# Keeping the state updates' B terms in SBUF, and sharing them between two engines, in a fused Mamba and mixture-of-experts kernel

## The chip, the cores and the metric

The kernel runs on the 8 cores of one Trainium2 chip. Each core takes one batch element (512 tokens of 128 features); the weights are the same on all cores, and the cores do not talk to each other. The metric is the device time in microseconds of the slowest core, as the median of several executions.

## The reference, cut to what matters

```
x = x + layernorm(mamba(layernorm(x)) + layernorm(x))
x = x + layernorm(experts(layernorm(x)))

mamba(xn):                                   # xn: 512 tokens x 128
  xi, z  = split(xn @ W_in)                  # 256 inner channels each
  xc     = silu(causal_conv4(xi) + conv_b)
  dt, B, C = split(xc @ W_xp)                # 8, 16 and 16 columns
  delta  = softplus(dt @ W_dt + dt_bias)
  for each token t, channel d, state n (16 states):
     h[d,n] = h[d,n] * exp(delta[d]*A[d,n]) + (delta[d]*xc[d]) * B[n]
     y[d]   = sum_n h[d,n] * C[n]
  y = (y + xc * D_skip) * silu(z)
  return y @ W_out

experts(x):                                  # 8 experts, weights of the best two of 8 logits
  w = softmax over the top two of (x @ W_router + b_router), 0 elsewhere
  return sum_e w[e] * (relu(x @ W1[e] + b1[e]) @ W2[e] + b2[e])
```

All eight experts are computed for all tokens. The term `(delta*xc) * B[n]` is called the drive below, and `exp(delta*A)` the decay.

## The kernel before, in words

The 512 tokens are four chunks (c = 0 to 3) of 128. The inner channels lie on the 128 partitions in two halves (NH = 2), time runs along the free dimension. The 16 states are handled as eight pairs (p = 0 to 7), so that one instruction covers 2 states x 2 halves x 128 times = 512 elements per partition. For each pair:

- TensorE spreads two rows of B over all partitions with two matmuls of 88 rows (`spread_b`, L840) into one of three PSUM banks `vb`, two pairs ahead of its use.
- VectorE multiplies them by `du` = delta*xc in place in that PSUM bank (`drive`, L1080), and then runs the recurrence as one scan (`scan`, L1094) from the decays `aring` (SBUF, made by ScalarE, L633) and the drives `vb` (PSUM) to `hst` (SBUF). For chunks 1 to 3 it adds the carried state to the first column of the drive (`add_carry`, L1103). Its order is written out: drive of pair i+1, scan of pair i, add_carry of pair i+1.
- GpSimd multiplies the states by C (`product_of`, L531; C comes spread from memory as `cb`), and for about half of the pairs adds the two states (L536).
- TensorE sums the products over the states with transposes into `ypsum` (`sum_states`, L864), which begins with `skip` (L852): `xc` times a diagonal matrix of `D_skip` (`diag`, made by GpSimd, L478), two full matmuls (four instructions) per chunk.

Behind each chunk follows its second half, woven into the next chunk's pairs by hand-written tables of steps (32 steps in a chunk, four in a pair): `gate` on VectorE (L1109), the projection and residual on TensorE, statistics, `x1` and `xf` on VectorE (L1013 to L1124), the router on TensorE (L903), the best two logits on VectorE (`top_two`, L1129 to L1138), the routing on GpSimd (L495 to L510, L514), and then eight experts of two layers each (TensorE L927 and L943, ScalarE L681, VectorE L1153). The first layer writes into two PSUM banks in turn, and in chunk 3 into these and the three `vb` banks. The output bias is a matmul of the routing weights with `b2` over 8 rows (`output_biases`, L911). What is left of chunk 3's experts runs as a tail after the last scan.

Each engine works strictly in the order of its own program; only semaphores connect them. SyncE issues the loads in a fixed order, among them the C rows from memory: `store_c`, then `load_c(c)`, spread over 128 partitions. In the GpSimd program the routing of a chunk (`pool_top`, `pool_mask`) stands ahead of the third product of the next chunk, and `step_input` (`du`, L483) of chunk 1 at step 24 of chunk 0.

Of the kernel before, what the change touches and what calls it, by code (L numbers as in the profile page):

```python
# [63 lines left out]
 'act_soft': 10}  # L64
# [8 lines left out]

# [117 lines left out]
def mamba_moe_kernel(nc, x, ln_g, ln_b, W_in, conv_w, conv_b, W_xp, W_dt, dt_bias, A_log, D_skip,  # L191
# [18 lines left out]
    SPREAD_AHEAD = 2  # L210
    RESIDUAL_AT = 3
    REST = T - P
    FIRST, LAST = 0, NCH - 1

    ctx = ExitStack()
    with ctx:
# [72 lines left out]
        wrT = sb("wrT", [E, T])  # L289
# [4 lines left out]
        c_dram = nc.dram_tensor("c_dram", [NCH, NST, P], F32, kind="Internal").ap()  # L294

# [24 lines left out]
        diag_made, pad_zeroed, idle_zeroed, ones_made = (sem("diag_made"), sem("pad_zeroed"), sem("idle_zeroed"), sem("ones_made"))  # L320
# [8 lines left out]
        c_stored = sem("c_stored")  # L329
        c_loaded = [sem(f"c_loaded{k}") for k in range(CBUF)]  # L330

        b_filled, drive_done, exp_done, scan_done = sem("b_filled"), sem("drive_done"), sem("exp_done"), sem("scan_done")
        a_first_done, carry_done, carry_added = sem("a_first_done"), sem("carry_done"), sem("carry_added")
# [24 lines left out]

        def hidden_bank(c, e):
            ring = hpsum if c < LAST else hpsum + vb_flat  # L360
            return ring[e % len(ring)]
# [20 lines left out]
        def _(sp):  # L382
# [19 lines left out]

            def store_c(g):
# [19 lines left out]
            sp.dma_start(b2s[:, :], b2).then_inc(ffn_loaded, 16)  # L423
# [14 lines left out]
        def _(pool):  # L438
# [36 lines left out]
            def skip_weights():  # L475
                pool.wait_ge(late_copied, 1)
                for h in range(NH):
                    last = pool.tensor_scalar(diag[:, h, :], ident[:, :], late_cols[:, DSC + h:DSC + h + 1], None, ALU.mult)  # L478
                last.then_inc(diag_made, 1)
# [43 lines left out]

            def product_of(c, p):
# [14 lines left out]
            def others(c, s):  # L539
                for k in range(1, NCH):  # L540
                    if STEPS * c + s == STEP_INPUT[k]:
                        step_input(k)
                for k, at in ((c - 2, s + STEPS), (c - 1, s)):
# [22 lines left out]
        def _(act):  # L566
# [174 lines left out]
        def _(pe):  # L741
# [102 lines left out]
            def skip(c):  # L844

                if c == 0:
                    pe.wait_ge(diag_made, 1)
                    pe.wait_ge(xnT_ready, 2)
                else:
                    pe.wait_ge(gated, c)  # L850
                for h in range(NH):
                    pe.matmul(ypsum[:, h * P:(h + 1) * P], xc[:, h, span(c)], diag[:, h, :], start=(h == 0), stop=False,  # L852
                              skip_group_check=True)
# [59 lines left out]
            def layer1(c, e):  # L913
# [3 lines left out]
                if c == LAST and e == 0:  # L917
                    pe.wait_ge(scan_done, NP * NCH)
# [87 lines left out]
        def _(dve):  # L1006
            dve.memset(xnT[:, 0:PAD], 0.0).then_inc(pad_zeroed, 1)
            dve.memset(idle[:, :], 0.0).then_inc(idle_zeroed, 1)
            dve.memset(ones[:, :], 1.0).then_inc(ones_made, 1)

# [41 lines left out]
            def split_xdbl(g):  # L1052
                n = P if g == 0 else REST
# [3 lines left out]
                else:  # L1057
                    dve.wait_ge(xdc_ready, g + 1)
                dve.tensor_copy(xd[:, group(g)], work[0:XR, 0:n]).then_inc(xd_high, 1)
                dve.wait_ge(xd_high, g + 1)  # L1060
                dve.tensor_tensor(xd[LOW_ROW:XR, group(g)], work[LOW_ROW:XR, 0:n],
                                  xd[LOW_ROW:XR, group(g)].bitcast(F32), ALU.subtract).then_inc(xd_ready, 1)
# [7 lines left out]

            def drive(c, p):
                i = NP * c + p
                if p == 0:
# [4 lines left out]
                dve.wait_ge(b_filled, i + 1)  # L1078
                v = vb[i % VB][:, :, :, :]
                dve.tensor_tensor(v, du[:, :, span(c)].unsqueeze(1).broadcast_to([P, 2, NH, P]),  # L1080
                                  v[:, :, NH - 1, :].unsqueeze(2).broadcast_to([P, 2, NH, P]), ALU.mult).then_inc(drive_done, 1)

            def scan(c, p):
# [6 lines left out]
                else:  # L1090
# [4 lines left out]
                                       aring[:, i % RA, :, :, :].rearrange("p s h t -> p (s h t)"), vb_flat[i % VB][:, :], 0.0,  # L1095
                                       ALU.mult, ALU.add).then_inc(scan_done, 1)

            def add_carry(c, p):
                i = NP * c + p
                dve.wait_ge(carry_done, 2 * (c - 1) + (1 if p < CARRY_SPLIT else 2))  # L1100
                dve.wait_ge(drive_done, i + 1)
                v = vb[i % VB][:, :, :, 0]
# [96 lines left out]
            for c in range(NCH):  # L1199
                for p in range(NP):  # L1200
# [3 lines left out]
                    if i < NP * NCH:  # L1204
                        drive(i // NP, i % NP)
# [35 lines left out]
```

## Time and profile before

| | us |
|---|---|
| median of 3 runs (range) | 135.01 (134.81 to 135.51) |
| the profiled execution, its time | 134.7 |
| its span on the slowest core (core 6) | 132.7 |
| TensorE busy | 115.3 (87%), 817 matmul instructions |
| ScalarE busy | 98.5 (74%) |
| VectorE busy | 91.3 (69%) |
| GpSimd busy | 76.0 (57%) |

The time is that of the whole program; the span runs from the first to the last instruction of a core, and some 2 us lie around it. Shares of busy time are means over stages with different limits: setup to about 16 us, chunks 0 and 1 to about 63 us, chunk 2 to 84 us, chunk 3 to 106 us, and the tail.

### The profile page before, as it was taken

What the parts mean: (1) busy time and instruction counts of PE and PEld (TensorE: products, weight loads), DVE (VectorE), ACT (ScalarE), POOL (GpSimd) and SP (SyncE); (2) the same over time, 40 slices, a digit from 0 to 9 for tenths busy, and PEclk for the clock granted to TensorE, in tenths of its full rate; (3) what the DMA queues carried; (4) which work ended last, traced back from release to release, by engine and by line L of the source; (5) the groups of instructions that cost most, each with busy time, mean ns of one, the idle gap of its engine ahead of it and who ended that gap; (6) DMA issues with size and microseconds to landing.
All of it is one profiled execution on the core that took longest, in us unless ns stands there. A gap on an engine that the chain in (4) does not pass through costs nothing.

```text
span 132.7 us, 2645 instructions; the slowest of 8 cores (129.7 to 132.7 us)
## 1 busy us (share of the span) xinstructions
PE 115.3 (87%) x817; PEld 100.3 (76%) x817; DVE 91.3 (69%) x238; ACT 98.5 (74%) x337; POOL 76.0 (57%) x124
## 2 busy tenths in 40 slices
PE   0517989999896989999999999899999899999980
PEld 0306747575565579999989899899999789999970
DVE  2294578276878869998789999969989524242252
ACT  3367799957897489997869999838999427709831
POOL 4027706976295967999708999972898600530000
PEclk9999999999999999999999999999999999999999
DMA  2650288400498979104500000000000000000001
GB/s 70 114 159 0 58 231 213 179 0 10 82 249 238 328 246 382 64 5 123 193 5 2 2 0 20 0 0 5 0 0 5 20 0 2 0 7 0 0 0 40
DMA packets 6397, 10.12 MB, mean 76 GB/s; under 512 B 1528, under 2 KB 3184, under 8 KB 6384
## 3 DMA queue, kind: packets, MB, share of 16 engines
q1 hardware_dynamic: 5964, 9.83, 25.2%
q10 hardware_dynamic: 420, 0.14, 0.4%
q8 instruction: 6, 0.10, 0.3%
q14 instruction: 7, 0.06, 0.2%
HBM read 9.67 MB, written 0.29 MB: 75 GB/s over the span
## 4 chain that ended last, share of the span: by engine, by line
PE 62%; DVE 14%; issue 8%; ACT 6%; POOL 4%; DMA 4%; SPq 1%; DVEq 0%; POOLq 0%
PE opsum L943 15%; PE hpsum L927 13%; PE ypsum L864 7%; DMA xs<-in_L_attn_x 4%; PE work L747 3%; PE hpsum L778 3%; PE vb L840 3%; PE ypsum L943 3%; PE vb L927 3%; DVE vb L1080 2%; DVE hst L1094 2%; PE work L806 2%; DVE stc L1013 2%; PE work L889 1%; PE opsum L795 1%
## 5 line engine op out<-in xcount | busy, mean ns | idle before, releaser
L531 POOL TENSOR_TENSOR pring<-hst,cb 128x512 f32<-128x512 f32 x32 | 40.8, 1276 | 10.3 <-DMA cb<-c_dram 6.7
L633 ACT ACTIVATE aring<-delta,Amat 128x127 f32<-128x127 f32 x128 | 41.0, 396 | 0.0
L1094 DVE TENSOR_TENSOR_SCAN hst<-aring,vb 128x512 f32<-128x512 f32 x32 | 38.8, 1213 | 1.1 <-ACT aring L633 1.1
L681 ACT ACTIVATE hb<-hpsum,b_cols 128x128 f32<-128x128 f32 x112 | 31.6, 380 | 1.4 <-PE hpsum L927 1.0
L927 PE MATMUL hpsum<-xft,w 128*128 128x128 f32 x224 | 30.3, 280 | 0.0
L943 PE MATMUL opsum<-w,hb 128*128 128x128 f32 x224 | 30.1, 278 | 0.1
L943 PEld LDWEIGHTS opsum<-w,hb 128*128 128x128 f32 x224 | 27.2, 192 | 0.4 <-issue 0.2
L927 PEld LDWEIGHTS hpsum<-xft,w 128*128 128x128 f32 x224 | 27.1, 192 | 0.4
L1080 DVE TENSOR_TENSOR vb<-du,vb 128x512 f32<-128x512 f32 x32 | 21.9, 688 | 4.2 <-PE vb L840 3.7
L1153 DVE SCALAR_TENSOR_TENSOR acc<-opsum,wr,acc 128x128 f32<-128x128 f32 x28 | 9.7, 345 | 10.7 <-PE opsum L943 6.8
L864 PE MATMUL ypsum<-ident,pring 128*128 128x128 f32 x100 | 15.8, 276 | 0.0
L840 PE MATMUL vb<-xd,pick 88*128 88x128 f32 x64 | 14.5, 318 | 1.0 <-DVE hst L1094 1.0
L864 PEld LDWEIGHTS ypsum<-ident,pring 128*128 128x128 f32 x100 | 11.6, 141 | 2.6 <-issue 1.4
L840 PEld LDWEIGHTS vb<-xd,pick 88*128 88x128 f32 x64 | 10.6, 212 | 3.1 <-DVE hst L1094 2.4
L536 POOL TENSOR_TENSOR pring<-pring 128x256 f32<-128x256 f32 x14 | 10.2, 729 | 1.1
L495 POOL TENSOR_SCALAR ex<-lg,mx 128x8 f32<-128x8 f32 x4 | 1.4, 348 | 16.4 <-DVE mx L1132 16.4
L778 PE MATMUL hpsum<-xnT,wconv 128*128 128x384 f32 x16 | 7.7, 622 | 0.0
L573 ACT ACTIVATE rsc<-mvc 128x1 f32<-128x1 f32 x8 | 1.6, 205 | 7.0 <-DVE mvc L1018 7.0
L778 PEld LDWEIGHTS hpsum<-xnT,wconv 128*128 128x128 f32 x16 | 3.7, 252 | 1.8 <-issue 0.9
L465 POOL TENSOR_TENSOR wconv<-win,conv_raw 128x128 f32<-128x128 f32 x8 | 3.8, 514 | 1.7 <-DVE xn L1031 1.7
L681 ACT ACTIVATE hb<-vb,b_cols 128x128 f32<-128x128 f32 x16 | 4.4, 374 | 0.5 <-PE opsum L943 0.5
L747 PE MATMUL work<-idle 128*128 128x512 f32 x10 | 4.7, 602 | 0.0
(139 smaller groups left out, 147.9 us busy)
## 6 DMA issues: line engine op xcount, KB each, us to landing
cb<-c_dram SPq DMA_DIRECT2D x8, 512.0 KB, 6.2
w<-in_L_ffn_W SPq DMA_DIRECT2D x2, 1024.0 KB, 9.9
conv_raw<-in_L_attn_conv_w SPq DMA_DIRECT2D x1, 512.0 KB, 5.0
out_x<-xo SPq DMA_DIRECT2D x4, 64.0 KB, 1.5
xs<-in_L_attn_x SPq DMA_DIRECT2D x1, 192.0 KB, 4.8
win<-in_L_attn_W_in ACTq DMA_DIRECT2D x1, 128.0 KB, 2.7
wz<-in_L_attn_W_in SPq DMA_DIRECT2D x1, 128.0 KB, 4.9
wout<-in_L_attn_W_out SPq DMA_DIRECT2D x1, 128.0 KB
```

The costliest lines, as they stand in the source:

```text
L531: pool.tensor_tensor(pring[:, i % RP, :, :, :], hst[:, 2 * p:2 * p + 2, :, :], cb[:, c % CBUF, 2 * p:2 * p + 2, :].unsqueeze(2).broadcast_ ...
L536: pool.tensor_tensor(pring[:, i % RP, 0, :, :], pring[:, i % RP, 0, :, :], pring[:, i % RP, 1, :, :], ALU.add).then_inc(p_ready, 1)
L633: act.activation(aring[:, i % RA, s, h, 1:P], delta[:, h, c * P + 1:(c + 1) * P], ACT.Exp, scale=Amat[:, h, n:n + 1]).then_inc(exp_done, 1)
L681: last = act.activation(hb[:, i % HID, f, :], hidden_bank(c, e)[:, f * P:(f + 1) * P], ACT.Relu, bias=b1_cols[:, u:u + 1])
L778: last = pe.matmul(hpsum[h][:, 0:REST], wconv[:, k, h * P:(h + 1) * P], xnT[:, k + P:k + T], start=(k == 0), stop=(k == TAPS - 1))
L840: last = pe.matmul(vb[i % VB][:, s, NH - 1, :], pick[:, n:n + 1].broadcast_to([XR, P]), xd[:, span(c)], start=True, stop=True)
L864: last = pe.matmul(ypsum[:, h * P:(h + 1) * P], pring[:, i % RP, s, h, :], ident[:, :], is_transpose=True, start=False, stop=(p == NP - 1 ...
L927: last = pe.matmul(hidden_bank(c, e)[:, f * P:(f + 1) * P], w1[:, e, f * P:(f + 1) * P], xft[:, c, :], start=True, stop=True)
L943: last = pe.matmul(bank[:, 0:D], hb[:, (E * c + e) % HID, f, :], w2[:, e, f, :], start=(f == 0), stop=(f == FC - 1))
L1080: dve.tensor_tensor(v, du[:, :, span(c)].unsqueeze(1).broadcast_to([P, 2, NH, P]), v[:, :, NH - 1, :].unsqueeze(2).broadcast_to([P, 2, NH, ...
L1094: dve.tensor_tensor_scan(hst[:, 2 * p:2 * p + 2, :, :].rearrange("p s h t -> p (s h t)"), aring[:, i % RA, :, :, :].rearrange("p s h t -> ...
L1153: dve.scalar_tensor_tensor(out=acc[:, c, :], in0=expert_bank(c, e)[:, 0:D], scalar=wr[:, c, e:e + 1], in1=acc[:, c, :], op0=ALU.mult, op1= ...
```

## The change

B is no longer spread by TensorE for chunks 2 and 3. Its rows go to memory once and come back spread over the partitions into a new SBUF tensor `bb`; the drives of these chunks are written to a ring of three SBUF buffers `dring`, from which the scan reads. Pairs 2 and 5 of both chunks have their drive made by GpSimd, two pairs ahead. The `vb` banks are then free, and the experts' first layer of chunks 1 to 3 goes round five banks. With these go smaller edits: `skip` transposes an `xc` already scaled by `D_skip` on GpSimd (`xcd`); `b2` and the routing weights are padded with zeros to 128 rows; the split of B into two parts covers only chunk 1. None of the step tables changes, but for `pool_skip`.

```diff
+POOL_DRIVES = {2: [0, 0, 1, 0, 0, 1, 0, 0], 3: [0, 0, 1, 0, 0, 1, 0, 0]}
+ 'pool_skip': 27
+    FROM_MEMORY, PARTS, RD = 2, 2, 3          # DRIVE_AHEAD = 2
-        b2s = sb("b2s", [E, D])
+        b2s = sb("b2s", [P, D])
-        diag = sb("diag", [P, NH, P])
+        xcd = sb("xcd", [P, NH, T])
-        xd = sb("xd", [XR, T], F32R)
+        xd = sb("xd", [XR, FROM_MEMORY * P], F32R)
+        bb = sb("bb", [P, NCH - FROM_MEMORY, NST, P])
+        dring = sb("dring", [P, RD, 2, NH, P])
-        wrT = sb("wrT", [E, T])
+        wrT = sb("wrT", [P, T])
+        b_dram = nc.dram_tensor("b_dram", [NCH - FROM_MEMORY, NST, P], F32, kind="Internal").ap()
...
+        def drive_of(c, p):
+            i = NP * c + p
+            return vb[i % VB][:, :, :, :] if c < FROM_MEMORY else dring[:, i % RD, :, :, :]
         def hidden_bank(c, e):
-            ring = hpsum if c < LAST else hpsum + vb_flat
+            ring = hpsum if c == 0 else hpsum + vb_flat
...
SyncE:
+            def store_b(): sp.dma_start(b_dram ..., xdc[RANK:RANK + NST, FROM_MEMORY * P:T] ...).then_inc(b_stored, 16)
+            def load_b(c): ... two loads of half the states, b_dram spread over 128 partitions into bb
             load_w1(0); store_c(1); load_c(1)
+            store_b()
             load_w1(1); load_w2(0)
+            load_b(2)
             load_c(2); load_w2(1)
+            load_b(3)
             load_c(3)
GpSimd:
-            def skip_weights():
+            def skip_input(g):
+                if g == 0: pool.wait_ge(late_copied, 1)
+                pool.wait_ge(xc_ready, NH * (g + 1))
                 for h in range(NH):
-                    last = pool.tensor_scalar(diag[:, h, :], ident[:, :], late_cols[...], None, ALU.mult)
+                    last = pool.tensor_scalar(xcd[:, h, group(g)], xc[:, h, group(g)], late_cols[...], None, ALU.mult)
+            def drive(c, p):
+                i = NP * c + p
+                pool.wait_ge(du_ready, c)
+                pool.wait_ge(b_loaded[c - FROM_MEMORY][p // (NP // PARTS)], 16)
+                if i >= RD: pool.wait_ge(scan_done, i - RD + 1)
+                pool.tensor_tensor(drive_of(c, p), du[...] broadcast, bb[:, c - FROM_MEMORY, 2 * p:2 * p + 2, :] broadcast,
+                                   ALU.mult).then_inc(pool_drive, 1)
+                if c == 0 and s == PREPARE["pool_skip"]: skip_input(1)      # in others()
+                    ahead = NP * c + p + DRIVE_AHEAD                         # ahead of product_of(c, p)
+                    if ahead < NP * NCH and by_pool(ahead // NP, ahead % NP): drive(ahead // NP, ahead % NP)
TensorE:
-                    pe.matmul(ypsum[...], xc[:, h, span(c)], diag[:, h, :], ...)
+                    pe.matmul(ypsum[...], xcd[:, h, span(c)], ident[:, :], is_transpose=True, ...)
-                if c == LAST and e == 0: pe.wait_ge(scan_done, NP * NCH)
+                if c == 1 and e == 0: pe.wait_ge(scan_done, NP * FROM_MEMORY)
-                            if VB <= ahead < NP * NCH:
+                            if VB <= ahead < NP * FROM_MEMORY:
                                 spread_b(ahead // NP, ahead % NP)
VectorE:
+            dve.memset(b2s[:, :], 0.0); dve.memset(wrT[:, :], 0.0)           # at the start
-                n = P if g == 0 else REST
+                n = P if g == 0 else (FROM_MEMORY - 1) * P                   # split_xdbl
-                v = vb[i % VB][:, :, :, :]                                   # drive
+                    b = bb[:, c - FROM_MEMORY, 2 * p:2 * p + 2, :]           # for c >= FROM_MEMORY, after its waits
+                v = drive_of(c, p)
-                                       aring[...], vb_flat[i % VB][:, :], 0.0, ALU.mult, ALU.add)   # scan
+                                       aring[...], drive_of(c, p)..., 0.0, ALU.mult, ALU.add)
+                        if not by_pool(i // NP, i % NP): drive(i // NP, i % NP)
```

## Rows read from the trace of the kernel before

**Rows 1.** Busy time in chunk 2's stretch, core 6 (PE, PEld, DVE, ACT, POOL)

```profile
63.50:84.50 21.00, 20.67 (x180) 20.03 (x178) 19.00 (x52) 18.88 (x74) 15.86 (x25) 1.00 0.08 31
```

**Rows 2.** Chain of waits, chunk 2: start, length, what

```profile
74.61 0.41 PE work L911 x2
75.02 1.09 PE hpsum L927 x8
...
76.54 0.18 PE vb L840 x2
76.72 0.94 PE opsum L943 x8
...
79.00 0.89 PE opsum L943 x8
```

**Rows 3.** Timeline of GpSimd in chunk 2, and VectorE's gate behind it

```profile
69.53 0.35 POOL L495 TENSOR_SCALAR ex<-lg,mx 128x8 f32<-128x8 f32 x1 [3.30 <-DVE mx L1132]
...
77.58 1.28 POOL L531 TENSOR_TENSOR pring<-hst,cb 128x512 f32<-128x512 f32 x1 [0.19 <-DVE hst L1094]
...
82.22 0.22 POOL L490 TENSOR_TENSOR carried<-a_first,hst 128x8 f32<-128x8 f32 x1 [0.19 <-DVE hst L1094]
82.39 1.28 POOL L531 TENSOR_TENSOR pring<-hst,cb 128x512 f32<-128x512 f32 x1
...
84.42 0.42 DVE L1109 TENSOR_TENSOR ygt<-ypsum,gz 128x256 f32<-128x256 f32 x1 [0.26 <-PE ypsum L864]
```

**Rows 4.** The same in chunk 3: its routing, last two products, gate

```profile
91.94 0.35 POOL L495 TENSOR_SCALAR ex<-lg,mx 128x8 f32<-128x8 f32 x1 [3.21 <-DVE mx L1132]
...
102.33 2.62 POOL L531 TENSOR_TENSOR pring<-hst,cb 128x512 f32<-128x512 f32 x2
...
105.83 0.42 DVE L1109 TENSOR_TENSOR ygt<-ypsum,gz 128x256 f32<-128x256 f32 x1
```

**Rows 5.** Groups of instructions: count, busy us, mean ns, idle before

```profile
L531 POOL TENSOR_TENSOR pring<-hst,cb 128x512 f32<-128x512 f32 x32 | 40.8, 1276 | 10.3 <-DMA cb<-c_dram 6.7 <-DVE hst L1094 1.9 <-PE ypsum L864 1.4
L1094 DVE TENSOR_TENSOR_SCAN hst<-aring,vb 128x512 f32<-128x512 f32 x32 | 38.8, 1213 | 1.1 <-ACT aring L633 1.1
L1080 DVE TENSOR_TENSOR vb<-du,vb 128x512 f32<-128x512 f32 x32 | 21.9, 688 | 4.2 <-PE vb L840 3.7 <-POOL du L483 0.3
L536 POOL TENSOR_TENSOR pring<-pring 128x256 f32<-128x256 f32 x14 | 10.2, 729 | 1.1
L478 POOL TENSOR_SCALAR diag<-ident,late_cols 128x128 f32<-128x128 f32 x2 | 1.4, 691 | 0.0
```

**Rows 6.** Timelines where VectorE and GpSimd overlap: three rows of core 1, then core 6

```profile
13.78 0.93 DVE L1068 TENSOR_TENSOR du<-delta,xc 128x128 f32<-128x128 f32 x2 [1.21 <-ACT delta L613]
45.32 1.27 POOL L531 TENSOR_TENSOR pring<-hst,cb 128x512 f32<-128x512 f32 x1
45.83 0.84 DVE L1124 TENSOR_SCALAR xf<-x,mvc,rsc 128x128 f32<-128x128 f32 x1 [0.51 <-ACT rsc L575]
...
14.31 0.55 DVE L1068 TENSOR_TENSOR du<-delta,xc 128x128 f32<-128x128 f32 x2 [1.20 <-ACT delta L613]
79.74 0.34 DVE L1169 SCALAR_TENSOR_TENSOR xo<-acc,rso,x 128x128 f32<-128x128 f32 x1
79.85 1.37 POOL L531 TENSOR_TENSOR pring<-hst,cb 128x512 f32<-128x512 f32 x1
89.43 0.35 DVE L1124 TENSOR_SCALAR xf<-x,mvc,rsc 128x128 f32<-128x128 f32 x1 [0.26 <-ACT rsc L575]
```

**Rows 7.** GpSimd at the end of chunk 0, and the gate of chunk 0

```profile
34.64 0.72 POOL L483 TENSOR_TENSOR du<-delta,xc 128x256 f32<-128x256 f32 x1 [1.45 <-ACT delta L620]
36.45 0.27 POOL L490 TENSOR_TENSOR carried<-a_first,hst 128x24 f32<-128x24 f32 x1 [1.10 <-ACT a_first L640]
...
40.11 0.42 DVE L1109 TENSOR_TENSOR ygt<-ypsum,gz 128x256 f32<-128x256 f32 x1 [1.05 <-PE ypsum L864]
```

**Rows 8.** SyncE's queue: the last C load

```profile
60.60 0.80 SPq L415 DMA_DIRECT2D cb<-c_dram  x2
```

More of the change, by code:

```diff
@@ L328, in mamba_moe_kernel @@
         dt_filled, delta_ready, du_ready = sem("dt_filled"), sem("delta_ready"), sem("du_ready")
-        c_stored = sem("c_stored")
+        c_stored, b_stored = sem("c_stored"), sem("b_stored")
+        b_loaded = [[sem(f"b_loaded{c}{part}") for part in range(PARTS)] for c in range(FROM_MEMORY, NCH)]
         c_loaded = [sem(f"c_loaded{k}") for k in range(CBUF)]
         b_filled, drive_done, exp_done, scan_done = sem("b_filled"), sem("drive_done"), sem("exp_done"), sem("scan_done")
+        pool_drive = sem("pool_drive")
         a_first_done, carry_done, carry_added = sem("a_first_done"), sem("carry_done"), sem("carry_added")
@@ L357, in adds_until, with by_pool, drives_until @@
             return sum(added(k, v) for k in range(NCH) for v in range(NP) if NP * k + v <= NP * c + p)
+        def by_pool(c, p):
+            return c >= FROM_MEMORY and POOL_DRIVES[c][p] == 1
+        def drives_until(c, p, pool_made):
+            return sum(by_pool(k, v) == pool_made for k in range(NCH) for v in range(NP) if NP * k + v <= NP * c + p)
+        def drive_of(c, p):
+            i = NP * c + p
+            return vb[i % VB][:, :, :, :] if c < FROM_MEMORY else dring[:, i % RD, :, :, :]
         def hidden_bank(c, e):
-            ring = hpsum if c < LAST else hpsum + vb_flat
+            ring = hpsum if c == 0 else hpsum + vb_flat
             return ring[e % len(ring)]
@@ L401, in load_w2, with store_b, load_b @@
                 sp.dma_start(w2[:, es, :, :], W2[es].rearrange("e (f p) n -> p e f n", p=P)).then_inc(w2_loaded[k], 16)
+            def store_b():
+                sp.dma_start(b_dram.rearrange("c n t -> n c t"),
+                             xdc[RANK:RANK + NST, FROM_MEMORY * P:T].rearrange("n (c t) -> n c t", t=P)).then_inc(b_stored, 16)
+            def load_b(c):
+                if c == FROM_MEMORY:
+                    sp.wait_ge(b_stored, 16)
+                for part in range(PARTS):
+                    ns = slice(part * NST // PARTS, (part + 1) * NST // PARTS)
+                    sp.dma_start(bb[:, c - FROM_MEMORY, ns, :].rearrange("p n t -> p (n t)"),
+                                 b_dram[c - FROM_MEMORY, ns].rearrange("n t -> (n t)").partition_broadcast(P)
+                                 ).then_inc(b_loaded[c - FROM_MEMORY][part], 16)
             def store_c(g):
@@ L542, in others @@
                         step_input(k)
+                if c == 0 and s == PREPARE["pool_skip"]:
+                    skip_input(1)
                 for k, at in ((c - 2, s + STEPS), (c - 1, s)):
@@ L560, in _ @@
                         carry(c + 1, slice(CARRY_SPLIT, NP))
+                    ahead = NP * c + p + DRIVE_AHEAD
+                    if ahead < NP * NCH and by_pool(ahead // NP, ahead % NP):
+                        drive(ahead // NP, ahead % NP)
                     product_of(c, p)
@@ L851, in skip @@
                 for h in range(NH):
-                    pe.matmul(ypsum[:, h * P:(h + 1) * P], xc[:, h, span(c)], diag[:, h, :], start=(h == 0), stop=False,
-                              skip_group_check=True)
+                    pe.matmul(ypsum[:, h * P:(h + 1) * P], xcd[:, h, span(c)], ident[:, :], is_transpose=True, start=(h == 0),
+                              stop=False, skip_group_check=True)
             def sum_states(c, p):
@@ L916, in layer1 @@
                     pe.wait_ge(delta_ready, NH)
[L917 to L918 removed]
+                if c == 1 and e == 0:
+                    pe.wait_ge(scan_done, NP * FROM_MEMORY)
                 if c == 0 and e % (E // 2) == 0:
@@ L1069, in first_step_input, with first_own @@
                 last.then_inc(first_du, 1)
+            def first_own(c, part):
+                size = NP // PARTS
+                return min((v for v in range(part * size, (part + 1) * size) if not by_pool(c, v)), default=NP)
             def drive(c, p):
                 i = NP * c + p
-                if p == 0:
+                if p == first_own(c, 0):
                     if c == 0:
@@ L1204, in _ @@
                     if i < NP * NCH:
-                        drive(i // NP, i % NP)
+                        if not by_pool(i // NP, i % NP):
+                            drive(i // NP, i % NP)
                     scan(c, p)
```

61 lines of the change are left out of this document (43 added, 18 removed).

## The prediction

> **What bounds the kernel now.** I read the stretches first, then the chain of waits, then the timelines of GpSimd and VectorE around the chunk turns, and last those places on any core where these two engines overlap.
>
> In chunk 2's stretch of 21.0 us TensorE is busy 20.7, VectorE 19.0, ScalarE 18.9 and GpSimd 15.9 [rows 1]. The chain of waits runs almost wholly through TensorE there [rows 2]. Taken alone this says: TensorE is the bound, take matmuls off it. But a chain goes back through whichever engine's queue is dense, and here more than one is. So the reader should follow one turn of the loop, from a chunk's routing to the next. It has two parts.
>
> Part A goes from the gate to the routing: gate at 84.42, routing at 91.94, 7.5 us [rows 3, 4]. It is a relay of short steps on VectorE, TensorE and ScalarE; GpSimd runs out of work in it and waits 3.21 us for VectorE's maximum before routing (3.30 in chunk 2).
>
> Part B goes from the routing to the next gate: 69.53 to 84.42, 14.9 us, and 91.94 to 105.83, 13.9 us. GpSimd starts it late, with products queued behind the routing, and then hardly rests: from 69.53 to the last product's end at 83.67 only the two waits of 0.19 us, and the gate stands 0.75 us behind that end, with the sums between [rows 3]. In chunk 3 the last product ends at 104.95 and the gate follows at 105.83 [rows 4]. So part B is GpSimd's, with TensorE and VectorE close beside it, whatever its mean share says.
>
> From the gate at 105.83 to the end TensorE runs the tail; its length is fixed by the order of the queue.
>
> **What is removed.** 32 spreads, 16 pairs of them. A pair costs TensorE 0.18 us and the next group 0.94 in place of 0.89: 0.23 us, 3.7 in all [rows 2]. The 8-row bias matmul takes 0.41 us and the layer-1 group behind it 1.09; at full height I expect two instructions of 0.11 (0.89 / 8) and 0.89 behind: 0.41 us less per chunk, four times. Two skip instructions fewer per chunk: 0.22. Some 6 us of TensorE's work goes in all, but in parts B it was no more than level with GpSimd, and in part A the relay waits for others, so before the tail I count none of it as time; only chunk 3's bias matmul lies in the tail: **-0.4**. If GpSimd were not the bound, about 5 us (below, first rival). VectorE loses four drives (0.69 each [rows 5]) and, at the turn of chunk 0, two thirds of the columns of its split of B; it waits for GpSimd there anyway: 0. The five banks free layer 1 of a wait for ScalarE that TensorE's dense queue hardly shows: 0. The two zero fills on VectorE come while it waits for the input: 0.
>
> **What is added on the DMA queues.** Two loads of 1 MB and one small store. The last C load is issued at 60.60 [rows 8], having waited for a product, and is needed some 25 us later, so SyncE has room; B for chunk 2 stands ahead of C for chunk 2 and is needed at about 57. I price it 0. If that cover were gone, a load of 1 MB would put 4 to 6 us on one pair.
>
> **Step 1, the scaling of xc on GpSimd.** The first part has the size of the old `diag` (0.69 each [rows 5]): 0. The second is new: two instructions over 384 columns, between `du` of chunk 1 (34.64) and the carry (36.45), which now waits 1.10 us for ScalarE [rows 7]. The nearest rows are 0.69 for 128 columns (three times that is 2.1) and 0.72 for 256 columns of two inputs [rows 5, 7], so one lies between 0.72 and 2.1; I take 1.2, nearer the second since part of 0.69 is fixed. Two are 2.4, less the 1.1 of the wait: the last products of chunk 0, the gate at 40.11 (VectorE waits 1.05 us ahead of it, for them) and all behind come **+1.3** later (0.3 to 3.1).
>
> **Step 2, four drives on GpSimd.** A product of the same shape takes 1.28 us, 1.24 from start to start. Pair 2's drive falls in part A, where GpSimd has over 3 us to spare: 0. Pair 5's stands ahead of the product of pair 3, in part B: +1.24, less the waits of 0.38 there, **+0.9** in chunk 2; in chunk 3 less about 0.4 of slack, **+0.8**. Lower bound 0 (were TensorE's gain to pay for it).
>
> **Step 3, VectorE's two inputs from SBUF.** Before, drive and scan read one input from SBUF and the other from PSUM. Afterwards both come from SBUF, in 12 drives and 16 scans, and in the small carry additions. Where do rows show such an instruction beside GpSimd? `du` of chunk 0 has two SBUF inputs: core 6 needs 0.55 us for its two, core 1, under GpSimd's work, 0.93. `xf` takes 0.35 alone and 0.84 on core 1, ending only 1.35 us after the start of a product that kept its 1.27; so the product shut VectorE out until about 1.0 us after its start. And the other way, a product that starts just behind a VectorE instruction with two SBUF inputs takes 1.37 [rows 6]. The 32 drives and scans of before show nothing of it (means of 688 and 1213 ns, products 1276 [rows 5]), though they run under products all the time: one SBUF input does no harm.
>
> So I treat the path as held by one engine at a time. Price of a hold, estimated: product or GpSimd drive 0.9 (1.0 less its own start), addition of half the size 0.45, scan 1.1, drive on VectorE 0.55 (records of 1.21 and 0.69 less ends that overlap the next). Chunk 2's part B has six scans, five VectorE drives, six products, three additions, one GpSimd drive and small routing operations (0.6): 6.6 + 2.75 + 5.4 + 1.35 + 0.9 + 0.6 = 17.6, and about 2 in which neither holds (some 25 hand-overs, VectorE's other work): 19.6 against 14.9, +4.7. Chunk 3's: five scans, three drives, six products, one addition, the drive, 0.6: 14.5 + 2 = 16.5 against 13.9, +2.6. Step 2 is inside these. Each part A has one or two blocks of its relay by a product (0.9 at most each): 0.8 twice, +1.6. Together **+8.9**. Bounds: nothing, if a scan does not hold the path as `du` did (then step 2 stands, +1.7); the whole records held, +21 (second rival).
>
> The sum, on the profiled execution's 134.7: 134.7 - 0.4 + 1.3 + 8.9 = **144.5**. That execution lies 0.3 us under the median of 135.0, inside the runs' spread, so I forecast 144.5.
>
> **Rivals.**
> - *TensorE was the bound, faster.* The chain of waits speaks for it. Then in chunks 2, 3 and tail 3.7 + 3 x 0.41 + 0.4 = 5.4 us go, and step 1 is swallowed: about 129.5. It decides if GpSimd keeps pace, that is if pair 5's drive costs the last product less than 0.4 us and no scan is held. Against it: the two waits of 0.19 are all the slack that GpSimd has. Chance 12%, and 5% for the two to cancel, about 135.
> - *The whole instruction is held.* Then chunk 2's part B is 6 x 1.21 + 5 x 0.69 + 6 x 1.28 + 3 x 0.73 + 1.28 plus 3.4 of small operations, 25.3 (+10.4); chunk 3's 6.1 + 2.1 + 7.7 + 0.7 + 1.3 plus 4.0, 21.9 (+8.0); parts A 1.3 each: 21.0, so 156.6. Against it: core 1's `xf` got through after 1.0 of a product's 1.27 us. Chance 15%, and from about 150 up. The Trainium skill (SBUF — State Buffer, Who interferes with whom) states this rule: a VectorE instruction with two SBUF inputs and a GpSimd instruction that reads SBUF exclude each other for the whole instruction. By that rule the time is the 156.6 of this rival; the trace agrees on the exclusion, and the 0.84 us of core 1 says that it ends before the product does.
> - *GpSimd alone.* Scans don't hold the path, the added work does count: 134.7 - 0.4 + 1.3 + 1.7 = 137.3. For it: no row has a long scan with two SBUF inputs. Chance 16%.
> - *B comes late.* 1 MB missing at 57 us would add 4 to 6 us; the queue is empty soon after 60.60. Chance 2%, about 140.
>
> My forecast, 139 to 150, has 50%. The range from 136.5 to 151.5 holds it, GpSimd alone, the late load and the lower edge of the whole hold, and leaves out the faster cases and the upper end; its own range is 139 to 150. This measurement can tell about 0.5% from no change: faster 12%, the same 7%, slower 81%.
>
> **What would show it.** Step 3: scans and drives of chunks 2 and 3 with lengths that scatter upwards from 1.21 and 0.69, to 2 us, and products above 1.28, while those of chunks 0 and 1 keep their lengths; TensorE idle in parts B. Step 2: no idle time on GpSimd from routing to last product. Step 1: the gate of chunk 0 at 41.4. The tail from the last gate to the end 0.4 shorter. I am wrong if the scans keep 1.21 and the loop still gets shorter, or if chunks 2 and 3 lengthen with every record unchanged.

## The result and the profile after

The changed kernel takes 157.0 us (median of 4, before 134.9 with it): a ratio of 1.163, interval 1.157 to 1.169. A few executions fall in a slower state, with the cores of one die at a lower granted clock (here one of 161.4 us), and are left out of the ratios and intervals. It is 22 us slower. I had forecast slower, 144.5, with a range up to 151.5; the time lies above it, and within 0.4 us of the rival "the whole instruction is held" (156.6).

The span of the slowest core grew from 132.7 to 155.1 us (core 6 before, core 7 after). VectorE's four gates and GpSimd's routings (`ex<-lg`) cut it into the same parts as in [rows 3, 4, 7]. Timeline of VectorE, then of GpSimd, in the changed kernel:

```profile
41.32 0.42 DVE L1184 TENSOR_TENSOR ygt<-ypsum,gz 128x256 f32<-128x256 f32 x1 [1.38 <-PE ypsum L922]
64.57 0.42 DVE L1184 TENSOR_TENSOR ygt<-ypsum,gz 128x256 f32<-128x256 f32 x1 [1.05 <-PE ypsum L922]
97.75 0.42 DVE L1184 TENSOR_TENSOR ygt<-ypsum,gz 128x256 f32<-128x256 f32 x1 [0.93 <-PE ypsum L922]
128.74 0.42 DVE L1184 TENSOR_TENSOR ygt<-ypsum,gz 128x256 f32<-128x256 f32 x1 [0.50 <-PE ypsum L922]
```

```profile
73.83 0.35 POOL L535 TENSOR_SCALAR ex<-lg,mx 128x8 f32<-128x8 f32 x1 [3.57 <-DVE mx L1207]
...
106.94 0.34 POOL L535 TENSOR_SCALAR ex<-lg,mx 128x8 f32<-128x8 f32 x1 [3.35 <-DVE mx L1207]
```

| stretch | before | after | difference |
|---|---|---|---|
| start to the gate of chunk 0 | 40.1 | 41.3 | +1.2 |
| to the gate of chunk 1 (before 61.9) | 21.8 | 23.3 | +1.5 |
| chunk 2, part A | 7.6 | 9.3 | +1.6 |
| chunk 2, part B | 14.9 | 23.9 | +9.0 |
| chunk 3, part A | 7.5 | 9.2 | +1.7 |
| chunk 3, part B | 13.9 | 21.8 | +7.9 |
| last gate to the end | 26.9 | 26.4 | -0.5 |

The groups that answer to [rows 5] (count, busy us, mean ns, idle before) show where it lies:

```profile
L581 POOL TENSOR_TENSOR pring<-hst,cb 128x512 f32<-128x512 f32 x32 | 46.0, 1442 | 10.2 <-DMA cb<-c_dram 4.6 <-DVE hst L1166 3.9 <-PE ypsum L922 1.6
L1166 DVE TENSOR_TENSOR_SCAN hst<-aring,dring 128x512 f32<-128x512 f32 x16 | 22.9, 1428 | 0.1
L1166 DVE TENSOR_TENSOR_SCAN hst<-aring,vb 128x512 f32<-128x512 f32 x16 | 19.4, 1212 | 0.8 <-ACT aring L688 0.8
L1152 DVE TENSOR_TENSOR vb<-du,vb 128x512 f32<-128x512 f32 x16 | 10.9, 686 | 5.1 <-PE vb L897 4.2 <-POOL du L523 0.8
L1152 DVE TENSOR_TENSOR dring<-du,bb 128x512 f32<-128x512 f32 x12 | 12.8, 1065 | 0.0
L1178 DVE TENSOR_TENSOR dring<-dring,carried 128x4 f32<-128x4 f32 x16 | 8.5, 529 | 3.1 <-POOL dring L570 3.1
L537 POOL TENSOR_SCALAR room<-mx 128x1 f32<-128x1 f32 x4 | 4.2, 1044 | 0.0
```

The two rows of scans are the clearest: the same instruction keeps 1212 ns where its second input lies in PSUM, and has 1428 where it lies in SBUF. The drives go from 686 to 1065. The small carry additions (128x4) go from 154 to 529 ns, the largest growth per element by far. On VectorE this makes 3.4 + 4.5 + 6.0 us, and 3.1 more waiting for GpSimd's drives.

The timelines show the exchange one by one. VectorE, then GpSimd, at the end of chunk 1 and in chunk 2's part B:

```profile
60.95 1.23 DVE L1166 TENSOR_TENSOR_SCAN hst<-aring,dring 128x512 f32<-128x512 f32 x1
62.10 1.16 DVE L1178 TENSOR_TENSOR dring<-dring,carried 128x4 f32<-128x4 f32 x1
...
74.38 0.68 DVE L1152 TENSOR_TENSOR dring<-du,bb 128x512 f32<-128x512 f32 x1
74.98 1.22 DVE L1166 TENSOR_TENSOR_SCAN hst<-aring,dring 128x512 f32<-128x512 f32 x1
...
77.59 0.16 DVE L1217 TENSOR_REDUCE sm<-ex 128x1 f32<-128x8 f32 x1 [1.34 <-POOL ex L550]
...
83.07 1.15 DVE L1152 TENSOR_TENSOR dring<-du,bb 128x512 f32<-128x512 f32 x1
84.14 2.29 DVE L1166 TENSOR_TENSOR_SCAN hst<-aring,dring 128x512 f32<-128x512 f32 x1
```

```profile
61.06 2.18 POOL L581 TENSOR_TENSOR pring<-hst,cb 128x512 f32<-128x512 f32 x1
...
74.44 1.78 POOL L537 TENSOR_SCALAR room<-mx 128x1 f32<-128x1 f32 x1
...
83.62 1.72 POOL L581 TENSOR_TENSOR pring<-hst,cb 128x512 f32<-128x512 f32 x1
```

The scan at 60.95 keeps its 1.2 us, and the product that starts 0.11 later takes 2.18 in place of 1.27: it waits for the scan. The addition at 62.10 then needs 1.16 us for four elements, to within 0.02 us of the product's end: it waits for the product. At 74.44 GpSimd's `room`, one element per partition, takes 1.78 in place of 0.30: it waits out the drive at 74.38 and the scan behind it, and VectorE in turn stands idle for 1.34 until the routing is through. From 83.07 on the two engines take turns: the drive ends at 84.22, the product behind it at 85.34, the scan behind that at 86.43. So in such a row a product takes 1.12 us and a scan 1.09, hardly less than their records of 1.27 and 1.21.

How full this makes part B can be worked out from the two timelines. In chunk 2's part B only some 0.6 of the 23.9 us lie outside the records of every GpSimd instruction and every VectorE instruction with two SBUF inputs; in chunk 3's it is 2.5 of 21.8, of which 2.1 lie behind the last product.

A second loss is in the granted clock. These are the parts of chunks 2 and 3 in the changed kernel, from the gate of chunk 1 on, and then the two parts B before (start:end, length, busy PE, PEld, DVE, ACT, POOL, granted clock); before, all four parts had 1.00:

```profile
64.57:73.83 9.26, 8.46 (x61) 8.22 (x60) 7.21 (x20) 4.84 (x19) 5.54 (x6) 0.82 0.37 113
73.83:97.75 23.92, 14.62 (x116) 13.03 (x114) 20.18 (x33) 15.20 (x58) 20.77 (x24) 0.95 0.01 4
97.75:106.94 9.19, 7.95 (x53) 7.75 (x54) 7.40 (x20) 3.81 (x15) 5.68 (x5) 0.76 0.01 2
106.94:128.74 21.80, 16.15 (x112) 14.85 (x110) 15.71 (x27) 12.38 (x47) 17.99 (x19) 0.86 0.01 4
```

```profile
69.53:84.42 14.89, 14.79 (x130) 14.38 (x128) 14.07 (x33) 14.43 (x56) 13.78 (x22) 1.00 0.02 6
91.94:105.83 13.89, 13.76 (x118) 13.05 (x116) 11.80 (x29) 12.20 (x47) 11.97 (x18) 1.00 0.02 6
```

In chunk 2's part B TensorE is busy 14.6 of 23.9 us, where it had been busy 14.8 of 14.9. The clock falls behind single idle stretches. Just ahead of chunk 2's part A TensorE stands idle for 2.18 us, waiting for GpSimd behind the product of 2.18 us:

```profile
64.10 0.44 PE L922 MATMUL ypsum<-ident,pring 128*128 128x128 f32 x2 [2.18 <-POOL pring L586]
```

The granted clock is 1.00 up to that wait and 0.50 from 66 to 68 us, which is the level of 1.2 in place of 2.4 GHz; over the whole part A it is 0.82. At 96.6 us, ahead of chunk 3's part A, TensorE has waited 2.61 us for GpSimd's last product, and the clock is 0.50 until 102 us. The chain of waits in chunk 2's part A has a group of eight layer-2 instructions at 1.71 us instead of 0.89:

```profile
64.53 1.46 PE hpsum L985 x8
66.00 0.43 PE work L937 x2
66.42 1.71 PE opsum L1001 x8
68.13 0.26 PE work L945 x2
68.39 0.46 PE work L947 x4
```

These groups stand between the gate and the statistics on VectorE, 4.3 us apart now and 2.7 before: that is part A's whole growth of 1.6. Chunk 3's part B has such a place at its end: behind a wait of 2.44 us TensorE has 0.52 of its clock from 126 us on, and from the last product's end to the gate it takes 2.1 us (0.9 before).

### The profile page after: what moved, and what is told of

It is laid out like the page before. It is cut to its first block, busy times and chain, and to the rows that moved or that the text cites. A ratio compares the mean times of both kernels' runs of the same rounds, so it can differ in the third digit from the quotient of the medians.

```text
span 155.1 us, 2583 instructions; the slowest of 8 cores (152.1 to 155.1 us)
## 1 busy us (share of the span) xinstructions
PE 119.5 (77%) x777; PEld 101.8 (66%) x777; DVE 104.6 (67%) x236; ACT 98.5 (63%) x337; POOL 96.8 (62%) x130
## 4 chain that ended last, share of the span: by engine, by line
PE 35%; POOL 21%; DVE 18%; issue 11%; ACT 9%; DMA 3%; SPq 1%; DVEq 0%; POOLq 0%
POOL pring L581 8%; PE opsum L1001 8%; DVE dring L1152 4%; PE hpsum L985 4%; DVE hst L1166 4%; PE hpsum L835 3%; ACT aring L688 3%; PE vb L985 3%; PE ypsum L922 3%; DMA xs<-in_L_attn_x 3%; PE ypsum L1001 2%; POOL room L537 2%; POOL dring L570 2%; ACT hb L738 2%; POOL xh L509 2%
## 5 line engine op out<-in xcount | busy, mean ns | idle before, releaser
L738 ACT ACTIVATE hb<-hpsum,b_cols 128x128 f32<-128x128 f32 x80 | 22.5, 378 | 6.8 <-PE hpsum L985 6.7
L1166 DVE TENSOR_TENSOR_SCAN hst<-aring,dring 128x512 f32<-128x512 f32 x16 | 22.9, 1428 | 0.1
L985 PE MATMUL hpsum<-xft,w 128*128 128x128 f32 x160 | 21.9, 283 | 0.0
L1166 DVE TENSOR_TENSOR_SCAN hst<-aring,vb 128x512 f32<-128x512 f32 x16 | 19.4, 1212 | 0.8 <-ACT aring L688 0.8
L1152 DVE TENSOR_TENSOR vb<-du,vb 128x512 f32<-128x512 f32 x16 | 10.9, 686 | 5.1 <-PE vb L897 4.2
L738 ACT ACTIVATE hb<-vb,b_cols 128x128 f32<-128x128 f32 x48 | 13.4, 361 | 0.8 <-PE opsum L1001 0.5
L985 PE MATMUL vb<-xft,w 128*128 128x128 f32 x96 | 13.6, 288 | 0.0
L1152 DVE TENSOR_TENSOR dring<-du,bb 128x512 f32<-128x512 f32 x12 | 12.8, 1065 | 0.0
L985 PEld LDWEIGHTS vb<-xft,w 128*128 128x128 f32 x96 | 12.8, 207 | 0.0
L535 POOL TENSOR_SCALAR ex<-lg,mx 128x8 f32<-128x8 f32 x4 | 1.4, 347 | 17.9 <-DVE mx L1207 17.9
L1178 DVE TENSOR_TENSOR dring<-dring,carried 128x4 f32<-128x4 f32 x16 | 8.5, 529 | 3.1 <-POOL dring L570 3.1
```

What stands on the lines that cost most here:

```text
L738: last = act.activation(hb[:, i % HID, f, :], hidden_bank(c, e)[:, f * P:(f + 1) * P], ACT.Relu, bias=b1_cols[:, u:u + 1])
L985: last = pe.matmul(hidden_bank(c, e)[:, f * P:(f + 1) * P], w1[:, e, f * P:(f + 1) * P], xft[:, c, :], start=True, stop=True)
L1166: dve.tensor_tensor_scan(hst[:, 2 * p:2 * p + 2, :, :].rearrange("p s h t -> p (s h t)"), aring[:, i % RA, :, :, :].rearrange("p s h t -> ...
L1178: dve.tensor_tensor(v, v, carried[:, c, 2 * p:2 * p + 2, :], ALU.add).then_inc(carry_added, 1)
```

## The experiments

Times are medians; beside them the ratio to the kernel before on the same chip, with its 95% interval. Where the interval is wide the kernel has two or three executions (the scan alone 146.4 and 147.2, without a ratio); differences of about 1 us between such kernels are not clear of noise.

| kernel | us | ratio (interval) |
|---|---|---|
| all drives on VectorE | 153.75 | 1.141 (1.134 to 1.149) |
| ring in PSUM, all drives on VectorE | 141.1 | 1.047 (1.040 to 1.055) |
| before, scan and addition from SBUF | 145.4 | 1.079 (1.065 to 1.094) |
| before, scan alone from SBUF | 146.8 | |
| before, small two-SBUF operations added | 137.1 | 1.018 (1.011 to 1.025) |
| their control, one input in PSUM | 134.9 | 1.001 (0.999 to 1.004) |
| before, no spreads in chunks 2, 3 | 135.7 | 1.007 (1.003 to 1.010) |
| before, four more GpSimd products | 135.95 | 1.010 (1.006 to 1.015) |
| before, padding | 133.8 | 0.994 (0.991 to 0.997) |
| before, padding and skip, step 27 | 134.96 | 1.006 (1.003 to 1.008) |
| before, padding and skip, step 23 | 133.4 | 0.993 (0.990 to 0.996) |
| GpSimd drives three pairs ahead | 160.1 | 1.193 (1.183 to 1.202) |
| products replaced by fills | 145.2 | 1.075 (1.058 to 1.093) |
| ring in PSUM, scaling at step 23 | 139.5 | 1.034 (1.017 to 1.051) |

**All drives on VectorE.**

```diff
-POOL_DRIVES = {2: [0, 0, 1, 0, 0, 1, 0, 0], 3: [0, 0, 1, 0, 0, 1, 0, 0]}
+POOL_DRIVES = {2: [0] * 8, 3: [0] * 8}
```

> The changed kernel with all 16 drives of chunks 2 and 3 on VectorE, none on GpSimd. Theory (VectorE instructions with two SBUF inputs and GpSimd instructions exclude each other): what costs is the scans, carry additions and drives that read SBUF twice, and they all stay; four GpSimd holds of about 1 us become VectorE holds of 0.55, and VectorE's two waits for GpSimd's late drives (3.1 us) go, so about 152 to 155, still over 15 us slower than before. Rival (GpSimd's four drives are the cost, by load and by lateness): about 140.

153.75 us, inside the theory's range. That the four drives stand on GpSimd and not on VectorE costs 3.3 of the 22 us; the rest is there without it.

**The ring in PSUM.**

```diff
-            return vb[i % VB][:, :, :, :] if c < FROM_MEMORY else dring[:, i % RD, :, :, :]
+            return vb[i % VB][:, :, :, :]
-            ring = hpsum if c == 0 else hpsum + vb_flat
+            ring = hpsum if c < LAST else hpsum + vb_flat
```

> As the kernel with all drives on VectorE, but the ring of chunks 2 and 3 lies in PSUM again (the three banks, which layer 1 then uses in chunk 3 only); B still comes from memory into SBUF. Scan and carry addition read one input from SBUF, the drive two. Theory: 16 scans and 16 carry additions stop excluding GpSimd, only 16 drives of some 0.55 us do; 139 to 143. Rival (B from memory, its transfers and SBUF reads are the cost): stays above 150.

141.1 us. Moving one operand of scan and addition back to PSUM gave 12.7 us, though VectorE does the same work and layer 1 has two banks again in place of five in chunks 1 and 2. Groups of this kernel:

```profile
L1166 DVE TENSOR_TENSOR_SCAN hst<-aring,vb 128x512 f32<-128x512 f32 x32 | 38.8, 1211 | 1.0 <-ACT aring L688 0.9
L1152 DVE TENSOR_TENSOR vb<-du,bb 128x512 f32<-128x512 f32 x16 | 13.5, 841 | 0.0
```

All 32 scans are at 1211 ns again; only the drives, which still read SBUF twice, are stretched.

**Scan and addition from SBUF, nothing else changed.** TensorE still spreads B.

```diff
-                dve.tensor_tensor(v, du[...], v[...], ALU.mult)
+                if c >= 2: dve.wait_ge(scan_done, i - 2)
+                dve.tensor_tensor(drive_of(c, p), du[...], v[...], ALU.mult)      # scan and add_carry read drive_of(c, p)
```

> The kernel before, TensorE still spreading B for all chunks, GpSimd making no drive; VectorE writes the drives of chunks 2 and 3 from PSUM into an SBUF ring, and scan and carry addition read that ring. Theory: scans and carry additions exclude GpSimd; 16 scans held or holding for some 0.5 us more each and 16 additions waiting for up to a product (mean 0.4 us over their own length): 146 to 150. Rival (a scan does not hold the path, only tensor-tensor operations do): 138 to 141, from the carry additions alone.

145.4 us, +10.6: just under the theory's 146, far above the rival.

**Scan alone from SBUF.**

```diff
+                other = carried[:, c, 2 * p:2 * p + 2, :] if c < 2 else vb[i % VB][:, :, :, 1]
-                dve.tensor_tensor(v, v, carried[:, c, 2 * p:2 * p + 2, :], ALU.add)
+                dve.tensor_tensor(v, v, other, ALU.add)
```

> The kernel that scans from an SBUF ring, but its carry additions in chunks 2 and 3 add a column of the PSUM bank instead of the carry, so they read SBUF once (the carry is left out of the computation there). Only the 16 scans have two SBUF inputs. Theory: scans hold and are held; of the 10.6 us of that kernel the additions, 0.27 us longer each and each giving GpSimd's work first place, made 3 to 5; so 140 to 142. Rival (only the small additions matter): 135 to 136.

146.8 us, 5 above my expectation and, within the noise, level with the kernel with both (145.4). The price that I gave to the additions was wrong: taking them out of the exclusion saved nothing. Additions, scans and GpSimd's products of this kernel:

```profile
L1101 DVE TENSOR_TENSOR_SCAN hst<-aring,dring 128x512 f32<-128x512 f32 x16 | 23.3, 1456 | 0.0
L1111 DVE TENSOR_TENSOR dring<-dring,vb 128x4 f32<-128x4 f32 x16 | 2.1, 131 | 0.0
L536 POOL TENSOR_TENSOR pring<-hst,cb 128x512 f32<-128x512 f32 x32 | 44.8, 1406 | 12.3 <-DMA cb<-c_dram 6.6 <-DVE hst L1101 3.5 <-PE ypsum L869 2.2
```

The additions are back at 131 ns, but the products, 1323 with them, are at 1406, and the gate of chunk 2 stands idle 3.88 us for GpSimd's last products where the other kernel's gate waits for nothing. My reading, which no run isolates: an addition that waits gives GpSimd its turn; where it doesn't wait, VectorE runs ahead and pays at the gate.

**Small operations with two SBUF inputs, and their control.**

```diff
                 dve.tensor_tensor(v, v, carried[:, c, 2 * p:2 * p + 2, :], ALU.add).then_inc(carry_added, 1)
+                if c >= 2:
+                    dve.tensor_tensor(spare[:, 2 * p:2 * p + 2, :], X, carried[:, c, 2 * p:2 * p + 2, :], ALU.mult)
# X: carried[:, c, 2 * p:2 * p + 2, :]   or, in the control, vb[i % VB][:, :, :, 1]
```

> The kernel before with one more VectorE instruction behind each carry addition of chunks 2 and 3: 128x4 elements, both inputs from SBUF, its result unused (16 in all). Theory: each waits for the GpSimd product or addition that is running, up to 1.1 us: mean length 0.4 to 0.8 us, the time 139 to 144. Rival (small instructions slip in, only long ones contend): mean 0.15 us, time below 137.

> As the kernel with the small two-input instructions behind the carry additions, but one of the two inputs comes from PSUM: the control. Theory: mean length 0.15 us, 0.05 us apart, time within 1 us of before. Rival (any further VectorE instruction at this place costs as much): the same time as the one with two SBUF inputs.

The control costs nothing that can be told (134.9), the other 2.3 us. Their groups, first with two SBUF inputs, then the control:

```profile
L1106 DVE TENSOR_TENSOR spare<-carried 128x4 f32<-128x4 f32 x16 | 4.9, 304 | 0.0
```

```profile
L1106 DVE TENSOR_TENSOR spare<-vb,carried 128x4 f32<-128x4 f32 x16 | 2.5, 157 | 0.0
```

Both of my numbers were too high for the first (0.4 to 0.8, 139 to 144) and the rival's too low: 2.4 us longer in sum, and 2.3 us of time. Perhaps a small operation meets a product less often where no other instruction is excluded; that is not shown.

**No spreads.**

```diff
-                            if VB <= ahead < NP * NCH:
+                            if VB <= ahead < NP * 2:
-                dve.wait_ge(b_filled, i + 1)
+                if c < 2: dve.wait_ge(b_filled, i + 1)
```

> The kernel before without the spreads of B for chunks 2 and 3: 32 matmuls of TensorE left out, the drives of these chunks multiply by what lies in the banks; so part of the computation is left out. Theory (GpSimd, not TensorE, sets parts B): 134 to 135. Rival (TensorE is the bound, as the chain of waits has it): 3.7 us less, 131.3.

135.7 us: the work that the change was to take off TensorE is worth nothing in this kernel, it is 0.9 us slower (why slower stays open; in its profile the stretch to the gate of chunk 1 and chunk 3's part B are longer, 22.5 for 21.8 and 14.9 for 13.9). The rival that TensorE is the bound falls.

**Four more GpSimd products.**

```diff
+                    if c >= 2 and p in (0, 3):
+                        pool.wait_ge(c_loaded[c % CBUF], ...)
+                        pool.tensor_tensor(spare[:, k, :, :, :], du[...], cb[...], ALU.mult)
```

> The kernel before with four more GpSimd multiplications of a product's shape, at the four places where the changed kernel has its GpSimd drives, their result unused. VectorE has no instruction with two long SBUF inputs. It measures step 2 by itself. Theory: +0.9 in chunk 2 and +0.8 in chunk 3, 136.7. Rival (GpSimd has room, TensorE is the bound): 135.0.

+1.3 us, parts B 0.65 longer each. GpSimd's slack was 0.2 us larger per part than I had counted, but step 2 stands, 1.3 for 1.7.

**Padding.**

```diff
-        b2s = sb("b2s", [E, D]);  wrT = sb("wrT", [E, T])
+        b2s = sb("b2s", [P, D]);  wrT = sb("wrT", [P, T])      # zero-filled once
```

> The kernel before with the biases and the turned routing weights padded to 128 rows, nothing else. Theory: only chunk 3's bias matmul counts, -0.4, 134.5. Rival (TensorE is the bound): four times 0.41 us, 133.4.

133.8 us, -0.8: between the two. The tail is 0.6 shorter in its profile, and the parts B 0.2 and 0.3, so in parts B TensorE's work was not quite without a price either.

**Padding and skip, the scaling at step 27 or 23.**

```diff
-                    pe.matmul(ypsum[...], xc[:, h, span(c)], diag[:, h, :], ...)
+                    pe.matmul(ypsum[...], xcd[:, h, span(c)], ident[:, :], is_transpose=True, ...)
+ 'pool_skip': 27          # or 23
```

> The kernel before with two of the small edits, as the change has them: padding to 128 rows, and skip as transposes of an xc scaled on GpSimd, its second part at step 27. Theory: the padding alone gave 0.8 us, step 1 costs 1.2 (the gate of chunk 0 came 1.2 later in the changed kernel), so 0.4 above before, 135.0. Rival (the delay at the end of chunk 0 is made up later, and the skip matmuls saved count): 133.4.

> The same with the scaling at step 23, ahead of chunk 0's sixth product, where GpSimd waits 1.26 us, and before the 1.45 us that it waits ahead of du. Theory: those waits take it up, the gate of chunk 0 stays at 40.1, and the time is that of the padding alone, 133.8, or up to 0.3 below. Rival (the scaling costs its 2.4 us wherever it stands): as the one with step 27.

134.96 and 133.4 us. The gate of chunk 0 is at 40.9 with step 27 and 40.0 with step 23; the place of two GpSimd instructions is worth 1.5 us. The gate explains 0.9 of it; the rest lies in the stretch behind, where the profiled core had a granted clock of 0.92 with step 27. The changed kernel has 1.00 there, so for its own step 1 the 1.2 us at the gate is the better figure. The version with step 23 beats both kernels (0.993, clear of no change); it keeps B in PSUM.

**GpSimd's drives three pairs ahead.**

```diff
-    SPREAD_AHEAD, DRIVE_AHEAD = 2, 2
+    SPREAD_AHEAD, DRIVE_AHEAD = 2, 3                        # ring of 4
```

> The changed kernel with GpSimd's drives issued three pairs ahead in a ring of four. Theory: VectorE's two waits for a late drive (3.1 us) go, the holds all stay: 153 to 156. Rival (the lateness is what GpSimd's drives cost, and the holds are not): below 148.

160.1 us, worse by 3, outside both. VectorE no longer waits for these drives, but they now stand ahead of a product that the sums wait for, and take 1720 ns each in place of 1403; the gate of chunk 1 waits 2.52 us (1.05 in the changed kernel). So removing the lateness alone gives nothing back.

**Products replaced by fills.**

```diff
-                pool.tensor_tensor(pring[...], hst[...], cb[...], ALU.mult).then_inc(product, 1)
+                    pool.memset(spare[:, :, :, :], 0.5)                        # for c >= 2
+                    pool.memset(pring[:, i % RP, :, :, :], 0.5).then_inc(product, 1)
```

> The changed kernel; GpSimd's products and additions of chunks 2 and 3 are replaced by fills of the same tiles (two fills of 512 elements for a product, one of 256 for an addition), which write SBUF and read nothing; so the states' products are left out of the computation there. Its four drives and its small routing work still read. Theory (GpSimd's reads exclude VectorE's second input): VectorE's scans of chunks 2 and 3 go back to a mean near 1.22 us and its drives to 0.69, but for what meets the four drives, and the time to 134 to 138. Rival (the SBUF ring, the broadcast B or GpSimd's writes stretch them): scans stay near 1.4, time above 148.

VectorE, where GpSimd runs fills and nothing else:

```profile
82.59 1.22 DVE L1175 TENSOR_TENSOR_SCAN hst<-aring,dring 128x512 f32<-128x512 f32 x1
84.64 1.22 DVE L1175 TENSOR_TENSOR_SCAN hst<-aring,dring 128x512 f32<-128x512 f32 x1
86.98 1.21 DVE L1175 TENSOR_TENSOR_SCAN hst<-aring,dring 128x512 f32<-128x512 f32 x1
```

The scans are at 1.22 us from the same SBUF ring beside writes (mean of all 16: 1.29, drives 0.72), so it is GpSimd's reading of SBUF that stretched them, not the ring, the loads or GpSimd's writes. But the time is 145.2, 7 above what I expected, and 10.6 above the kernel before. GpSimd in this kernel:

```profile
74.37 1.78 POOL L538 TENSOR_SCALAR room<-mx 128x1 f32<-128x1 f32 x1
79.51 1.97 POOL L571 TENSOR_TENSOR dring<-du,bb 128x512 f32<-128x512 f32 x1
88.34 1.65 POOL L531 TENSOR_TENSOR carried<-a_first,hst 128x8 f32<-128x8 f32 x1 [1.07 <-DVE hst L1175]
```

The few reads left are routing, carry and drive; each waits out a scan, and VectorE waits for the routing and the drives. Cut into the same parts, the profile shows where the 10.6 us lie. Parts B are 17.9 and 16.6 us long: 3.0 and 2.7 above before, in place of 9.0 and 7.9 in the changed kernel. The end of chunk 1 is as in the changed kernel (+1.5), since its products are no fills; TensorE stands idle for 2.17 us there too, and the parts A behind are 1.6 and 1.3 longer at granted clocks of 0.83 and 0.81. The rest is step 1 (+1.1) and the shorter tail (-0.6). So taking away most of GpSimd's reads gave back two thirds of the loss in parts B. What is left there stands on small reads and drives on the relay between the engines, such as the 1.78 us of `room`.

**Ring in PSUM, scaling at step 23.**

```diff
- 'pool_skip': 27          # in the kernel with the ring in PSUM
+ 'pool_skip': 23
```

> The kernel with the ring of chunks 2 and 3 in PSUM and all drives on VectorE, with the scaling of xc at step 23 in place of 27. Against the kernel with padding and scaling at step 23 alone (133.4) only the 16 drives that read du and B from SBUF, the loads of B and the missing spreads are left. Theory: 1.5 us less than with step 27, 139.6, so 6.2 us for 16 drives, of which 0.15 us each, 2.5 in all, in their own lengths. Rival (the scaling at step 27 is hidden once VectorE and GpSimd hold each other up): 141.

139.5 us, as the theory had it. Against the version with padding and step 23 that is 6.1 us for 16 drives with both inputs in SBUF, with TensorE's 32 spreads gone.

Put together: scans and additions +10.6, drives +6.1, GpSimd's drives +3.3, step 1 +1.5, the other small edits -1.0: 20.5 of the 22.1 us. The parts cost more together than alone: scans and additions are worth 12.7 where the drives read SBUF twice as well, and 10.6 where they don't.

## Why the prediction was wrong

- **What bounds the kernel: right.** Without the spreads it is no faster (135.7), with four more products on GpSimd it is 1.3 slower.
- **What is removed: right in kind.** -0.4 for the tail's bias matmul; the tail became 0.5 shorter. The padding alone gives 0.8, some of it ahead of the tail.
- **DMA: right.** The first drive that reads `bb` waited for no load.
- **Step 1: right.** The gate of chunk 0 was forecast at 41.4 and stands at 41.32 (+1.2 for +1.3).
- **Step 2: right in kind,** 1.3 for 1.7 in the kernel before. Its sign missed: GpSimd has idle time in the changed kernel's part B of chunk 2, 1.16 and 1.22 us for scans that themselves had waited.
- **Step 3: the mechanism right (two SBUF inputs on VectorE and GpSimd's reads take turns), the size wrong, and this is the term that failed:** +8.9 priced, some 21 measured (parts B +9.0 and +7.9, parts A +1.6 and +1.7, the end of chunk 1 +1.5, less a little that is step 2's). Three pieces of it:
  - *The sum of holds in parts B* (+4.7 and +2.6, that is 19.6 and 16.5 us, for 23.9 and 21.8). It priced GpSimd's side too low. For six products, three additions, a drive and the small operations of chunk 2's part B it has 5.4 + 1.35 + 0.9 + 0.6 = 8.3 us, though GpSimd had been busy there for 13.8 us and a drive was to come. A part of that is the price of a hold: in a row a product takes 1.12 us, not 0.9, and an addition 0.58 (one at 87.86 ends at 88.91, behind a drive that ends at 88.33), not 0.45; that makes 1.9 of the missing 4.3 us in chunk 2. The rest is the routing and the other small operations on GpSimd, priced at 0.6, for which 13.8 us less the six products and three additions leave 4.0. The 2 us that I allowed for neither engine holding the path make up for only a part of that, and the rows have 0.6 us of such time. A plain sum comes close (an estimate from these rows): GpSimd's 13.8, a drive of 1.2, six scans of 1.09 and five drives of 0.55 on VectorE make 24.3 us, for 23.9. For chunk 3 it is 12.0 + 1.2 + 5 x 1.09 + 3 x 0.55 = 20.3, for 21.8, of which 2.1 lie behind the last product. So hardly anything of the two engines' reading overlapped, where my sum let GpSimd's records run under VectorE's for almost half of their length.
  - *The clock in parts A* (0.8 each for 1.6). I had priced blocks by a product; what the rows show is TensorE at a mean granted clock of 0.82 and 0.76, after it had been idle for 2.18 and 2.61 us behind GpSimd.
  - *The end of chunk 1* (nothing for 1.5). The first two drives and scans of chunk 2 lie there, and the product of 2.18 us with them.
- **The hold of a product.** I took 0.9 us from `xf` on core 1, a single instruction with one tensor input and two columns of scalars, and not of the kind in question. The addition at 62.10 waited 1.02 us longer than its own length, for a product that had begun to read only when the scan released it at about 62.1, and the turns from 84.22 on give 1.12.
- **The rival of the whole instruction** gave 156.6, +10.4 and +8.0 in parts B, and the run has +9.0 and +7.9. Its mechanism is the one that the rows bear out, but for 0.1 to 0.15 us at each change of turns. That its total comes within 0.4 us is in part luck: it had 1.4 us too much in chunk 2's part B and nothing for the end of chunk 1 (+1.5), and its 2.6 for parts A were to be blocks by a product, where the run has 3.3 by the clock. The Trainium skill (SBUF — State Buffer, SBUF: two separate sides) has the exclusion last for the whole instruction, and only against GpSimd instructions that read SBUF. The runs agree with the second half (scans at 1.22 beside fills), and with the first to within 0.15 us of a product's record.
- The range left out the rival that it named. Its bound was worked out (156.6) and I let core 1's one `xf` stand against it.

## What to carry to other kernels

When VectorE and GpSimd work side by side, count for every VectorE instruction how many of its inputs lie in SBUF; the second one makes it take turns with everything that GpSimd reads there, and the spare PSUM bank that holds one operand is worth more than the matmuls that fill it (12.7 us here). To price such a turn-taking, start from the whole busy time of the engine that already fills the stage, its small instructions included, and add what the other engine will hold: here 24.3 us by that sum for 23.9 measured, where a sum of shortened holds had 19.6. Then look at who waits behind: a short instruction on the relay can wait out two long ones of the other side, and TensorE, left idle for over 2 us, came back at half its clock. And look at which engine a part waits for before buying time on the one that is 87% busy.

## What the runs showed of the hardware that I had not expected

An instruction of one element per partition on GpSimd took 1.78 us in place of 0.30, and one of four elements on VectorE 1.16 in place of 0.14, each waiting for the other engine's long instructions. Taking the carry additions out of the exclusion did not help (146.8 against 145.4). GpSimd's fills of 128x512 (0.52 us) ran beside two-input scans without touching them. TensorE, idle for 2.18 and 2.61 us just before, came back at a granted clock of 0.50, which gives parts A a mean of 0.82 and 0.76, and a group of eight matmul instructions took 1.71 us there for 0.89.
